# Decoder layer with mixture of experts: two of eight weighted sums moved from VectorE to ScalarE and GpSimd

## What was changed

For experts 0 and 1 of each pair (`OFF` = 2) ACT reads the bank with `Copy` and the token's weight as its scale, and writes to a new buffer `share`; POOL adds `share` to `x2` in place. DVE combines experts 2 to 7, the first of them behind POOL's last addition for that pair. PE's wait for a free bank goes by ACT's signal for the first two experts and by DVE's for the others. In the first pair the Newton steps of the second half still follow the third combine, which is now that of expert 4, and the statistics precede the first. POOL's loop over pairs is written out.

```diff
+OFF = 2
+ON = E - OFF
...
+            def scale_expert(p, e, first=False):
+
+                act.wait_ge(expert_done, E * p + e + 1)
+                if not first:
+                    act.wait_ge(part_added, 2 * OFF * (p - 1) + 2 * e + 2)
+                for u in range(2):
+                    nc.scalar.activation(share[:, e, u], ps_expert[e % EXPERT_BUFS][:, u * D:(u + 1) * D], ACT.Copy,
+                                         scale=weight[:, bass.ds(2 * p + u, 1), e:e + 1].rearrange("p o e -> p (o e)")
+                                         ).then_inc(part_ready, 1)
+
             x2_norm(0)
             x2T_out(0)
             for e in range(E):
                 relu(e, e, e < HID_BUFS)
                 if e == 1:
                     gate_exponent(0)
+                if e == 5:
+                    act.wait_ge(gating, GATING_OPS)
+                    for f in range(OFF):
+                        scale_expert(0, f, True)
             relu(E, 0)
             relu(E + 1, 1)
             x2_norm(1)
             relu(E + 2, 2)
+            scale_expert(1, 0)
             x2T_out(1)
             relu(E + 3, 3)
+            scale_expert(1, 1)
             gate_exponent(1)
             with act.Fori(1, B // 2 - 1) as p:
                 for e in range(4, E + 4):
                     relu(E * p + e, e % E)
+                    if E + AHEAD <= e < E + AHEAD + OFF:
+                        act.wait_ge(gating, 2 * GATING_OPS)
+                        scale_expert(p + 1, e - E - AHEAD)
...
+            def add_part(p, e):
+
+                for u in range(2):
+                    pool.wait_ge(part_ready, 2 * OFF * p + 2 * e + u + 1)
+                    if e > 0:
+                        pool.wait_ge(part_added, 2 * OFF * p + 2 * (e - 1) + u + 1)
+                    nc.gpsimd.tensor_tensor(x2[:, 2 * p + u], x2[:, 2 * p + u], share[:, e, u], ALU.add).then_inc(part_added, 1)
+
             split_x2T(0)
             split_x2T(1)
             for e in range(E):
                 split_hidden(e, e, e < HID_BUFS)
+                if e == 6:
+                    add_part(0, 0)
+            add_part(0, 1)
             split_hidden(E, 0)
             split_hidden(E + 1, 1)
             split_x2T(2)
             split_hidden(E + 2, 2)
             split_x2T(3)
+            add_part(1, 0)
             split_hidden(E + 3, 3)
-
-            with pool.Fori(1, B // 2 - 1) as p:
+            add_part(1, 1)
+
+            for p in range(1, B // 2 - 1):
                 for e in range(4, E + 4):
                     split_hidden(E * p + e, e % E)
+                    if E + AHEAD <= e < E + AHEAD + OFF:
+                        add_part(p + 1, e - E - AHEAD)
                     if e in ROOT_AT:
...
-            def combine(p, e, first=False):
-
-                k = E * p + e
-                dve.wait_ge(expert_done, k + 1)
+            def combine(p, e):
+
+                dve.wait_ge(expert_done, E * p + e + 1)
                 for u in range(2):
-                    if not first:
-                        dve.wait_ge(combined, 2 * k + u - 1)
+                    if e == OFF:
+                        dve.wait_ge(part_added, 2 * OFF * p + 2 * (OFF - 1) + u + 1)
+                    else:
+                        dve.wait_ge(combined, 2 * ON * p + 2 * (e - OFF) + u - 1)
...
-            for e in range(E):
-                combine(0, e, e == 0)
-                if e == 0:
+            for e in range(OFF, E):
+                if e == OFF:
                     statistics([x2[:, b] for b in range(HB, B)], here=True)
-                if e == 2:
+                combine(0, e)
+                if e == OFF + 2:
                     root_here(HB)
...
             dve.wait_ge(x2_ready, B)
             statistics([x2[:, 0], x2[:, 1]])
-            combine(1, 0)
-            combine(1, 1)
             gate_order(1)
...
             with dve.Fori(2, B // 2) as p:
-                for e in range(E):
+                for e in range(OFF, E):
                     combine(p, e)
-                    if e == 0:
+                    if e == OFF:
                         finish(p - 2)
                         statistics([row(x2, 2 * (p - 1)), row(x2, 2 * (p - 1) + 1)])
...
-                    pe.wait_ge(combined, 2 * (k - EXPERT_BUFS) + 2)
+                    q, f = (p, e - EXPERT_BUFS) if e >= EXPERT_BUFS else (p - 1, e + E - EXPERT_BUFS)
+                    if f < OFF:
+                        pe.wait_ge(part_ready, 2 * OFF * q + 2 * f + 2)
+                    else:
+                        pe.wait_ge(combined, 2 * ON * q + 2 * (f - OFF) + 2)
```

More of the change, by code:

```diff
@@ L136, in program @@
         hT_lo = sb("hT_lo", [HID, HID_BUFS, 2 * S], F32R)
+        share = sb("share", [S, OFF, 2, D])
         final = x1
@@ L183, in program @@
         h_done, h_ready, expert_done, combined = sem("h_done"), sem("h_ready"), sem("expert_done"), sem("combined")
+        part_ready, part_added = sem("part_ready"), sem("part_added")
         final_ready = sem("final_ready")
```

## The program it belongs to

```python
xt = x.reshape(B * S, D)
gate = xt @ wg                                   # 8 experts
top_val, top_idx = jax.lax.top_k(gate, TOP_K)    # 4 of 8
gs = jax.nn.softmax(top_val, axis=-1)
gs_eff = jnp.ones_like(gs) + gs - jax.lax.stop_gradient(gs)
h = jax.nn.relu(jnp.einsum('nd,ehd->neh', xt, w1))
out_all = jnp.einsum('neh,eoh->neo', h, w2)
out_k = jnp.take_along_axis(out_all, top_idx[:, :, None], axis=1)
out = jnp.einsum('nk,nko->no', gs_eff, out_k)
x = _layernorm(x + out)
```

## Where the time went without the edit

| | |
|---|---|
| time, median of 3 | 235.74 us (233.38 to 235.77) |
| the profiled execution | 235.27 us, span 233.4 us, granted PE clock 0.981 |
| busy in the span | PE 87%, DVE 80%, POOL 70%, ACT 48% |
| chain that ended last | PE 47%, DVE 26%, issue 12%, POOL 9% |
| `combine` (L824) | 64 operations, 26.6 us busy, 474 ns each |
| `split_hidden` (L524) | 32 operations, 24.2 us busy, 762 ns each |
| `relu` (L350), of two | 32 operations, 12.3 us busy, 386 ns each |

### One profiled run, no edit

The page is one execution under the profiler, slowest core; times in us unless marked ns, Lnnn a source line. Parts: engine busy times, 40 slices in busy tenths (PEclk is TensorE's granted clock), DMA queues, the critical chain, the costliest instruction groups (busy, mean ns, idle before and its releaser), DMA issues.

```text
span 233.4 us, 5010 instructions
## 1 busy us (share of the span) xinstructions
PE 204.1 (87%) x1290; PEld 147.9 (63%) x1290; DVE 187.2 (80%) x452; ACT 111.5 (48%) x421; POOL 164.2 (70%) x298
## 2 busy tenths in 40 slices
PE   8998799979989898997688799978999699999940
PEld 8865465746565565753455355644799698999930
DVE  0329868897978878798579789989899999787894
ACT  2058778776867876766411300003334563444410
POOL 2063636698988989898968999998855337868560
PEclk9889999999999999999999999999999999999995
DMA  6997000000000000500001232322000000010102
GB/s 156 325 382 292 27 0 24 3 22 6 22 0 22 0 0 0 180 4 0 24 22 54 81 91 93 90 91 90 0 3 0 0 4 0 0 48 0 46 0 91
DMA packets 10515, 13.38 MB, mean 57 GB/s; under 512 B 1376, under 2 KB 9696, under 8 KB 10112
## 3 DMA queue, kind: packets, MB, share of 16 engines
q1 hardware_dynamic: 9920, 12.73, 16.9%
q10 hardware_dynamic: 576, 0.43, 0.8%
HBM read 12.11 MB, written 1.05 MB: 56 GB/s over the span
## 4 chain that ended last, share of the span: by engine, by line
PE 47%; DVE 26%; issue 12%; POOL 9%; DVEq 3%; ACT 1%; POOLq 0%; ACTq 0%
PE bank L965 8%; PE bank L897 6%; PE bank L915 5%; PE bank L966 4%; DVE rowmax L622 4%; PE bank L1086 4%; PE bank L1087 3%; PE bank L1088 3%; PE bank L923 3%; DVE x_sb L824 3%; POOL skip_ctx L443 3%; PE bank L880 2%; PE bank L937 2%; POOL kv L427 2%; DVE probs L635 2%
## 5 line engine op out<-in xcount | busy, mean ns | idle before, releaser
L384 POOL TENSOR_TENSOR kM<-kT,const_sb 128x512 f32<-128x512 f32 x32 | 35.8, 1150 | 22.3 <-ACT kT L249 21.8
L258 ACT ACTIVATE probs<-bank,bound 128x128 f32<-128x128 f32 x128 | 45.5, 379 | 2.3 <-DVE bound L627 2.0
L915 PE MATMUL bank<-kM,qT 128*128 128x512 f32 x64 | 35.6, 640 | 2.5 <-POOL kM L384 1.1
L524 POOL TENSOR_TENSOR hT_lo<-probs,hT_hi 128x256 fp32r<-128x256 f32 x32 | 24.2, 762 | 16.2 <-PE bank L1088 9.9
L965 PE MATMUL bank<-kv,toep_sb 128*128 128x512 f32 x64 | 33.1, 599 | 2.3 <-DVE z L697 1.2
L427 POOL TENSOR_TENSOR kv<-vT,ctx_c 128x512 f32 (+1 forms) x32 | 33.8, 1081 | 0.4 <-PE bank L966 0.4
L824 DVE SCALAR_TENSOR_TENSOR x_sb<-bank,weight,x_sb 128x256 f32<-128x256 f32 (+1 forms) x64 | 26.6, 474 | 3.6 <-PE bank L1088 3.4
L635 DVE TENSOR_TENSOR probs<-probs,inv_sum 128x512 f32<-128x512 f32 x32 | 27.2, 849 | 1.1
L258 ACT ACTIVATION_READ_ACCUMULATOR probs<-bank,bound 128x1 f32 x128 | 27.8, 217 | 0.0
L622 DVE TENSOR_REDUCE rowmax<-bank 128x4 f32<-128x512 f32 x32 | 21.8, 681 | 6.6 <-PE bank L915 6.5
L267 ACT COPY probsT<-bank 128x512 f32<-128x512 f32 x32 | 19.0, 592 | 17.0 <-PE bank L923 16.3
(11 more groups left out here) (100 smaller groups left out, 456.3 us busy)
## 6 DMA issues: line engine op xcount, KB each, us to landing
toep_sb<-in_toep SPq DMA_DIRECT2D x32, 128.0 KB, 2.0
ffn_sb<-in_ffnT SPq DMA_DIRECT2D x2, 1024.0 KB, 7.6
w_sb<-in_WT SPq DMA_DIRECT2D x2, 512.0 KB, 6.5
xT_sb<-in_xT SPq DMA_DIRECT2D x8, 128.0 KB, 2.1
ctx_r<-in_ctx_rows SPq DMA_DIRECT2D x1, 1024.0 KB, 9.9
x_sb<-in_x SPq DMA_DIRECT2D x1, 1024.0 KB, 12.2
ctx_c<-in_ctx_cols SPq DMA_DIRECT2D x1, 1024.0 KB, 12.7
out<-x SPq DMA_DIRECT2D x8, 128.0 KB, 1.7
```

The lines of the kernel that those rows point to most:

```text
L258: ins = nc.scalar.activation(probs[:, par, w * S:(w + 1) * S], ps_scores[par][:, w * S:(w + 1) * S], ACT.Exp, bias=bound[:, par, w:w + 1], ...
L384: nc.gpsimd.tensor_tensor(kM[:, slot, c, e], kT[:, slot, c].unsqueeze(1).to_broadcast([128, GH, S]), head_mask[:, e].unsqueeze(2).to_broad ...
L915: mm(ps_scores[e][:], qT[:, slot, c], kM[:, slot, c, e].rearrange("p w s -> p (w s)"), start=True, stop=True).then_inc(scores_done, 1)
```

## Expected

TensorE was taken to bound the expert stage from 198.9 us on. Losses of +4, +1 in each of two pairs and +3 summed to +9, cut to +8.3 for overlap: 244.0 us predicted, range 239.0 to 248.5.

## On the chip

Change in run time: +5.8%.

| | before | after |
|---|---|---|
| time, median | 234.57 us (4 runs, 233.38 to 235.77) | 248.64 us (4 runs, 248.35 to 248.92) |
| ratio, 95% interval | | 1.0585 (1.0525 to 1.0646) |
| span of the profiled execution | 233.4 us | 246.6 us |
| granted PE clock, mean | 0.981 | 0.939 |
| DVE busy | 187.2 us (80%) | 177.2 us (72%) |

DVE has 10 us less to do, POOL 11.5 us more, and the kernel is 14.1 us slower. The windows of the changed kernel show where. Columns as in the earlier trace rows: stretch, length, each engine's busy us in the order PE, PEld, DVE, ACT, POOL, then granted clock, DMA.

A forecast was written before the change was run, and what follows sets the result against it.

The forecast's parts named there:

- PE's two stands in pair 0: TensorE idle 1.05 us in each of two windows from 177 to 188 us; the change could win those 2.1 us.
- PE bounds the stage from 198.9 us on: Expert stage: TensorE is busy 11.50 us of 11.50 in one pair of batches, while POOL has 8.14 us of work.
- DVE's first combine near 184.2 us, the offset near 189, worth +4: Pair 0: first combine waits for POOL's last addition, offset comes late, TensorE stands; with ACT's scaling, +4 us.
- 8 splits, 12 root steps and 4 additions: POOL's work of about 12.2 us a pair against TensorE's 11.2 to 11.5: +1 us in each of two pairs.
- POOL stands some 3 us for DVE's guess: Root step after the splits: DVE begins its round only after POOL's addition, so POOL stands some 3 us, +3 us.
- some will overlap: Whole expert stage: the terms sum to +9 us, taken as +8.3 because some of them will overlap.
- DVE's tail of about 1.3 us at the end: End of kernel: DVE's run of 14 combines ends at 225.77; the change could win about 1.3 us there.

## Afterwards

### Why the kernel became slower, and where the prediction held

The main cause is what now stands ahead of what in the queues of POOL and DVE, in three parts, each taken away by a run: two are new waits, the third is POOL's own time for the additions. The feed-forward stage, from POOL's third split to the end, went from 59.05 to 71.75 us. POOL makes 32 splits, eight for each pair of batches; they are numbered 0 to 31 here.

- DVE's guess for POOL's Newton steps came behind the combine of expert 2 instead of expert 0. With DVE's norm and statistics moved ahead of that combine, and POOL's work as it was, the stage fell by 6.25 us (ratio 1.033 instead of 1.0585). This is the largest part.
- In pair 0 DVE's first combine waited behind POOL's additions, and a bank of PE, the relu behind it and the offset of the second half behind that; ACT's scalings ahead of a relu took 0.57 us more. With pair 0 put back alone the stage fell by 3.55 us.
- POOL's additions lie in its queue ahead of splits that PE waits for. With both parts above undone the stage was 62.18 us; with the additions cut to 16 of 256 columns as well, 58.66 us. That is 3.5 us.

With all three gone it was 0.4 us below before, and the time the same (ratio 0.9997): eight combine operations fewer on DVE in pairs 2 and 3, and four in pair 1, are worth almost nothing. PE's two stands in pair 0, 2.1 us together, were there again, since pair 0 was put back; no run shows whether fewer combines can win them.

Step by step:

1. *PE bounds the stage from 198.9 us on; DVE holds it only at two places in pair 0 and at the end.* The first part held: with both repairs and narrow additions PE was busy 18.00 us of 18.00 from 206 to 224 us. With additions of full width POOL held it now and then (5.54 us of 6 in the middle third). At the end DVE held nothing (see 6).

2. *DVE's first combine near 184.2 us, the offset near 189, worth +4.* The places held: 184.71 and 189.22. So nearly did the size: POOL's first operation on the turned second half came 3.5 us later in the stage, and no later than before once pair 0 was put back (2.8 us later with pair 0 alone changed). By the trace about 1.3 us of that are slow matmuls, which the step had not counted. But from there to split 12 another 1.8 us were lost (5.3 in all), and 1.7 stayed with pair 0 put back. That is the additions of pair 1, around the second half's splits, a place that the sum had no term for; with narrow additions those splits took 2.1 us less.

3. *8 splits, 12 root steps and 4 additions are 12.2 us against 11.2 to 11.5, +1 in each of two pairs.* It held: with the guess repaired the two pairs took 12.72 and 12.43 us instead of 11.61 and 11.41, so +1.1 and +1.0, and with narrow additions 11.37 and 11.36. The page's POOL share, 70%, would have said that there is room; the stretch said that there is not.

4. *POOL stands some 3 us for DVE's guess, since DVE begins only after POOL's addition.* The stand was 2.58 us, and PE's behind it 2.86; with the slow matmuls behind it the place cost 4.0 us. The reason given was half wrong: with that wait taken away alone POOL still stood 2.01 us, because the guess had moved behind expert 2's combine, and PE makes expert 2 later than expert 0.

5. *The sum is +9, some will overlap, so +8.3, 244.0 us.* This is the step that failed: the sum was too small by three terms put at nothing, and the 0.7 us for overlap was taken off with no run behind it (the gains of the two repairs add to within 0.3 us). 14.1 us were measured, and 248.64 us lies 0.14 above the range. In the stage the terms come to 12.7 us: 3.5 for pair 0 where 4 were put, 2.1 for POOL's queue in the two rounds where 2 were put, 4.0 at the guess where 3 were put, and 1.8 for pair 1's additions (item 2) and 1.35 in the last pair, where nothing was put. The third term put at nothing is PE's clock, and it lies inside two of these. After its two long stands PE ran at the lower of its two levels (1.2 GHz instead of 2.4). PE's timeline in pair 0 of the changed kernel, and the granted clock (behind the busy time) in the stretches after both stands, and in a third one between them:

```profile
182.58 0.28 PE L1124 MATMUL bank<-x2T_lo,ffn_hi 128*128 128x256 f32 x1
182.69 0.28 PE L1125 MATMUL bank<-x2T_hi,ffn_hi 128*128 128x256 f32 x1
185.94 0.55 PE L1123 MATMUL bank<-ffn_hi,hT_lo 128*128 128x256 f32 x1 [2.97 <-DVE x_sb L863]
...
187.15 0.41 PE L1125 MATMUL bank<-ffn_hi,hT_hi 128*128 128x256 f32 x1
187.36 0.41 PE L1123 MATMUL bank<-x2T_hi,ffn_lo 128*128 128x256 f32 x1
```

```profile
185.90:189.00 3.10, 3.06 (x14) 0.50 0.02 5
196.15:199.40 3.25, 3.25 (x16) 0.50 0.00 0
219.50:223.30 3.80, 3.80 (x19) 0.55 0.01 2
```

Matmuls start 0.21 us apart instead of 0.12. About 14 and 15 of them behind the two stands at 0.09 us more are 1.3 and 1.4 us, 2.7 together. That it was on the path is borne out in the second place: the stretch from split 20 to split 28 gave back 3.96 us once the stand was gone, and the stand had been 2.58. No run held the clock up by itself, so the 2.7 us are read from the trace, not isolated. The middle stretch, where POOL had no pause from 194.30 to 209.30 us, shows that a low clock need not cost anything: with DVE's norm and statistics moved ahead it lasted 7.0 us instead of 3.25,

```profile
197.80:204.80 7.00, 7.00 (x35) 0.53 0.00 1
```

and the time up to split 20 was the same to 0.01 us. The Trainium skill, "TensorE: Matmul & The Clock Gate", "Why this matters for your kernels", warns of a fall to the low state after idle gaps between bursts of matmuls; at the two stands the trace agrees, with gaps of 2.97 and 2.86 us, but ahead of the middle stretch PE had stood only 0.80 us.

The last pair's 1.35 us is PE's and DVE's. PE's last expert needs the bank that DVE empties with expert 3's combine, and this stood behind norm and statistics:

```profile
235.91 0.35 PE L1123 MATMUL bank<-ffn_hi,hT_lo 128*128 128x256 f32 x1 [1.55 <-DVE x_sb L863]
```

6. *DVE's tail of about 1.3 us at the end could be won.* There was none to win. In the kernel before DVE's fourteen operations end at 225.77 us, but PE's last matmul starts only at 224.35:

```profile
224.35 0.28 PE L1088 MATMUL bank<-ffn_hi,hT_hi 128*128 128x256 f32 x1
```

From POOL's last split to the end it took 10.53 us before, and 10.48 to 10.60 in the three kernels with norm and statistics moved ahead. The stretch from split 28 was shorter in two of them (13.84 and 13.72 us against 14.79) because split 28 itself had come late behind POOL's additions, and three splits followed at once (3.24 us instead of 4.26); with narrow additions it was 14.65. In the change as made the last split to the end took 12.89 us (item 5).

### What to carry to other kernels

Before work is moved to an engine with idle time on the page, lay out that engine's queue in order, and ask of each piece put in who waits for what stands behind it; POOL was 70% busy, and 12 additions of 0.74 us still cost 3.5 us. If the first items of a loop move to another engine, whatever was hung on "after the first item" (here statistics that a third engine waits for) moves later with them: hang it on the work it needs instead; that was worth 6.25 us. Where PE is what the stage waits for, price a stand of about 3 us at the stand plus a stretch of slow matmuls behind it. And before a run of operations at the end is counted as a tail to win, look at when the last input to it was made.

### What the runs showed of the hardware that was not expected

DVE's smallest operations waited for whole operations of POOL. With POOL adding and splitting without a pause, in the kernel whose additions went to a spare buffer, DVE's Newton operations on 128x4 elements started 0.70 us apart, one to each POOL operation, and took 0.64 to 0.67 us; once POOL was idle they took 0.16. In the changed kernel as it stands POOL was idle there (185.96 to 189.61 us) and all nine took 0.16 (187.45 to 189.18 us), so there this cost nothing. In the kernel with the spare buffer the slow ones took 3.0 us more, most of what DVE's earlier start had won. The Trainium skill, "SBUF — State Buffer", "SBUF: two separate sides", describes a port pair that either VectorE or GpSimd holds for a whole instruction while the other is blocked, where the VectorE operation reads two inputs from SBUF; the trace agrees for these two-input operations. Two inputs were not needed for it: with pair 0 put back and the guess ahead, TENSOR_SCALAR operations of one 128x2 input, 0.17 us elsewhere, took 0.62 to 0.76 beside POOL's.

PE's clock held through short stands: it stayed at 1.00 over the two of 1.05 us before, and the matmuls behind the 1.55 us at 235.91 started 0.11 to 0.12 us apart from the second on. But it also fell without a long one: in the changed kernel it was low from 196.15 us on, behind 0.80 us idle and 16 gate matmuls of 128x8, while in the kernel before it stayed at 1.00 behind the same 16 with no wait ahead of them.
